# Projections in an unbroken order beside attention, with the rank product four steps later and two projections beside each output projection

**Profile.** How to read it: one execution, slowest core, us unless ns; L and a number is a source line. 1 busy time by engine, 2 the same in 40 slices (tenths; PEclk the granted TensorE clock), 3 DMA queues, 4 the chain that set the end, 5 groups by cost and what they waited for, 6 DMA issues and landing times.

```text
span 1414.2 us, 25976 instructions
## 1 busy us (share of the span) xinstructions
PE 1239.7 (88%) x8965; PEld 1125.0 (80%) x8965; DVE 763.0 (54%) x2145; ACT 475.0 (34%) x1083; POOL 461.5 (33%) x579
## 2 busy tenths in 40 slices
PE   2677999999999999999999999989881699999991
PEld 1566888888988888888888888878771689999991
DVE  4386264674574575557547446565553345555554
ACT  0343543543242344234234234223220323333330
POOL 5540232432362263254235235235253011121110
PEclk9877996996696697689669669666755899999996
DMA  8401000000000000000000000000004831111128
GB/s 175 86 27 44 9 1 1 10 2 9 13 14 9 11 16 9 9 16 11 1 16 11 9 3 16 9 4 15 9 18 102 189 102 42 39 39 42 39 66 240
DMA packets 62965, 52.58 MB, mean 37 GB/s; under 512 B 29071, under 2 KB 57220, under 8 KB 62869
## 3 DMA queue, kind: packets, MB, share of 16 engines
q1 hardware_dynamic: 42003, 35.90, 10.2%
q0 software_dynamic: 11024, 12.83, 3.4%
q10 hardware_dynamic: 9842, 2.57, 0.9%
HBM read 32.69 MB, written 18.48 MB: 36 GB/s over the span
## 4 chain that ended last, share of the span: by engine, by line
PE 70%; DVE 14%; DMA 6%; issue 4%; ACT 2%; POOL 2%; ACTq 1%; DVEq 0%; SPq 0%; POOLq 0%
PE bank L1372 13%; PE bank L1443 8%; PE s_pair L1546 8%; PE bank L1479 7%; PE bank L1558 6%; PE bank L1429 6%; PE bank L1490 5%; PE s_pair L1416 3%; PE s_pair L1412 3%; PE bank L1494 2%; DMA y_d<-y_row,xt 2%; PE bank L1513 1%; DVE score L1148 1%; DMA xt<-xs_d 1%; DVE txt_h L1005 1%
## 5 line engine op out<-in xcount | busy, mean ns | idle before, releaser
L729 POOL TENSOR_TENSOR score<-score,smax 96x384 f32<-96x384 f32 x192 | 160.8, 838 | 407.4 <-DVE smax L1151 406.3
L1443 PE MATMUL bank<-v,eT 96*96 96x65 f32 (+1 forms) x1536 | 190.7, 268 | 0.6 <-ACT eT L868 0.6
L1443 PEld LDWEIGHTS bank<-v,eT 96*96 96x96 f32 x1536 | 184.1, 201 | 2.9 <-ACT eT L868 0.9
L868 ACT COPY eT<-bank 96x384 f32<-96x384 f32 x192 | 91.2, 475 | 231.8 <-PE bank L1429 231.8
L1546 PE MATMUL s_pair<-xT,w_now 96*128 96x128 f32 (+1 forms) x1296 | 156.4, 277 | 3.2 <-DVE w_now L464 1.8
L1546 PEld LDWEIGHTS s_pair<-xT,w_now 96*128 96x128 f32 (+1 forms) x1296 | 154.6, 194 | 3.8 <-DVE xT L1262 3.8
L782 POOL DMA_INDIRECT y_d<-y_row,xt x54 | 51.9, 962 | 248.6 <-DVE y_row L1285 248.6
L1429 PE MATMUL bank<-ident,score 96*96 96x96 f32 x768 | 121.5, 290 | 1.7 <-ACT score L873 1.7
L1558 PE MATMUL bank<-w_now,hidT 128*128 128x192 f32 x648 | 117.4, 332 | 0.0
L710 POOL TENSOR_TENSOR ln_rstd<-ln_var,neg_half 96x1 f32<-96x1 f32 (+2 forms) x72 | 48.9, 681 | 208.9 <-DVE ln_var L1191 114.2
L1151 DVE TENSOR_REDUCE smax<-score 96x4 f32<-96x384 f32 x192 | 105.4, 549 | 6.6
(11 more groups left out here) (240 smaller groups left out, 2321.1 us busy)
## 6 DMA issues: line engine op xcount, KB each, us to landing
experts_w<-in_L_ffn_w SPq DMA_DIRECT2D x16, 576.0 KB
xt<-xs_d SPq DMA_DIRECT2D x54, 97.0 KB, 1.9
r_d<-r_out SPq DMA_DIRECT2D x8, 279.0 KB
txt_d<-txt_h SPq DMA_DIRECT2D x22, 84.0 KB, 1.7
h_in<-txt_d SPq DMA_DIRECT2D x8, 231.0 KB
last_r<-r_d SPq DMA_DIRECT2D x3, 576.0 KB, 7.6
last_ya<-y_d SPq DMA_DIRECT2D x3, 576.0 KB, 8.7
last_yb<-y_d SPq DMA_DIRECT2D x3, 576.0 KB, 7.1
```

The lines of the kernel that those rows point to most:

```text
L729: pool.tensor_tensor(score[:, k % 4], score[:, k % 4], smax[:, k % 4].unsqueeze(2).broadcast_to([SL, UH, SL]), ALU.subtract).then_inc(s["s ...
L868: act.copy(eT[:, k % 2, :], t_bank[k % 2][0:SL, 0:UH * SL]).then_inc(s["et_out"], 1)
L1443: ins = pe.matmul(z_bank[k % 2][0:SL, h * w:(h + 1) * w], eT[:, k % 2, at * SL:(at + 1) * SL], v, start=True, stop=True)
```

**Old kernel.**

| | before |
|---|---|
| median time | 1413.28 us (1407.27 to 1414.42, 3 runs) |
| profiled execution | 1415.96 us, span 1414.2 us |
| mean granted clock of TensorE | 0.805 |
| TensorE matmul busy | 1239.7 us (88%), 8965 |
| VectorE busy | 763.0 us (54%) |
| ScalarE busy | 475.0 us (34%) |
| GpSimd busy | 461.5 us (33%) |

**Computes.**

```python
h = concat([tok(x), txt(...)], axis=1)                    # 32 x 93 x 192
n = _layernorm(h)
q, k, v = n @ W_Q + b_Q, n @ W_K + b_K, n @ W_V + b_V     # 12 heads x 64
z = softmax(causal(q @ k.T / 8)) @ v
h = h + z @ W_O + b_O
# feed-forward block, on ln(h)
x = _layernorm(h)
y = _ln(x, ln1); q, k, v = y @ qkv_w                      # 12 heads x 16
x = x + softmax(q @ k.T / 4) @ v @ proj_w + proj_b
h2 = _ln(x, ln2); logits = h2 @ gate_w + gate_b
wts, sel = top_k(logits, 2); wts = softmax(wts)
res = sum_e cw[:, e] * (gelu(h2 @ w1[e] + b1[e]) @ w2[e] + b2[e])
out = h + x + res
```

**Change tried.** No arithmetic changes. (1) The 20 wide products of the next group go 1, 1, 1, 0, 0, 2 to the six steps of each sequence, the two beside the output projection `wo`; before, they stood one to a step in places 2 to 21. (2) The turns `nT` of a group are made a round earlier, in places 20 and 21, so `nT` and `nT_lo` have two buffers, `h_in` three, and `r_out` one. (3) `zT`, `yT` and `qk2` come one step later after their sequence, and so does the normalisation `NORM1`. (4) The statistics of `ln0` move from place 14 to 6 and its normalisations from 19 to 12. (5) The rank product comes three steps later, routing stage 4 four steps later, and the scatter three. The other edits of the diff give buffers their new index.

```diff
@@ -84,11 +84,12 @@
 ROUND = G * PER
 
 
-AFTER = {"zT": 9, "wo": 11, "yT": 13, "qk2": 14, "v2": 16, "z2T": 28, "pj": 30, "h2T": 33}
-NORM1, NORM3 = AFTER["wo"] + 1, AFTER["pj"] + 1
+AFTER = {"zT": 10, "wo": 11, "yT": 14, "qk2": 15, "v2": 16, "z2T": 28, "pj": 30, "h2T": 33}
+NORM1, NORM3 = AFTER["wo"] + 2, AFTER["pj"] + 1
 GATE = PER * (G - 1) + AFTER["h2T"] + 1
-EX, RANK, SCATTER = GATE + 2, GATE + 4, GATE + 6
-RES, STATS0, NORM0 = 2, 14, 19
+EX, RANK, SCATTER = GATE + 2, GATE + 7, GATE + 9
+WIDE = (1, 1, 1, 0, 0, 2)
+RES, STATS0, NORM0, TURN0 = 2, 6, 12, 20
 STEPS = PER * (B - G) + SCATTER + TOPK * G
@@ -123,14 +124,14 @@
 def fills_of(t):
 
     if t < 0:
-        return projections(0)
+        return projections(0)[:-2] + [("nT", 1, 0), ("nT", 1, 1)] + projections(0)[-2:]
     n, place = divmod(t, ROUND)
     wide = []
     if n + 1 < NG:
-        if place < 2:
-            wide = [("nT", n + 1, place)]
-        elif place < 2 + len(projections(0)):
-            wide = [projections(n + 1)[place - 2]]
+        first = place // PER * sum(WIDE) + sum(WIDE[:place % PER])
+        wide = projections(n + 1)[first:first + WIDE[place % PER]]
+    if n + 2 < NG and 0 <= place - TURN0 < 2:
+        wide += [("nT", n + 2, place - TURN0)]
     own = []
     for what, after in AFTER.items():
         q = seq_at(t, after)
@@ -207,8 +208,8 @@
         neg_half = sb("neg_half", [SL, G])
         from_end = sb("from_end", [SL, E])
         dest0 = sb("dest0", [SL, G, TOPK])
-        h_in = sb("h_in", [SL, 2, G, D])
-        nT = sb("nT", [HALF + 1, 2, GT])
+        h_in = sb("h_in", [SL, 3, G, D])
+        nT = sb("nT", [HALF + 1, 2, 2, GT])
         v1 = sb("v1", [SL, 2, G, HEADS, DH1 + 1])
         v2 = sb("v2", [SL, 2, HEADS, DH2 + 1])
         runsum = sb("runsum", [SL, E])
@@ -234,10 +235,9 @@
 
         scope[0] = weights_scope
         kT = sb("kT", [128, 2, PAIRS, GT])
-        nT_lo = sb("nT_lo", [HALF, 2, GT])
+        nT_lo = sb("nT_lo", [HALF, 2, 2, GT])
         n0 = sb("n0", [SL, G, D])
 
-        filler = sb("filler", [128, 4 * KP + KP // 128 * D + 2 * KP + 4 * D - 2 * PAIRS * GT - 2 * GT - G * D])
 
 
         text_scope = ctx.enter_context(ExitStack())
@@ -280,7 +280,7 @@
         y0 = sb("y0", [SL, 2, D])
         n1_pb = sb("n1_pb", [SL, G, D])
         x2 = sb("x2", [SL, 2, D])
-        r_out = sb("r_out", [SL, 2, G, D])
+        r_out = sb("r_out", [SL, G, D])
         yT = sb("yT", [HALF, 2, 2, SL])
         h2T = sb("h2T", [HALF, 2, GT])
         qT = sb("qT", [128, 2, PAIRS, GT])
@@ -324,7 +324,7 @@
             patchT_done patchT_out img_done img_ready img_stored
             f1_ready f1T_done f1T_ready merge_done blend_half merged sines_copied f2T_done f2T_ready feat_done gelu_done seg_chain text_ready
             text_stored0 text_stored1 attn_w_loaded attn_vec_ready qkv_w_loaded weights_split nT_hi
-            h_loaded0 h_loaded1 res_ready n1pb_ready
+            h_loaded0 h_loaded1 h_loaded2 res_ready n1pb_ready
             fill_done fill_free0 fill_free1 score_done score_out smax_done shifted exp_done et_done et_out pv_done zinv_done z_out
             r_ready r_stored0 r_stored1 route gap_ready ex_ready  pos_ready rows_copied scattered0 scattered1 counts_done tables
             tables_ready tails_stored0 tails_stored1 spare_stored zero_rows_ready attn_end moe_ones
@@ -530,10 +530,10 @@
 
             def load_h(n):
 
-                at_least(sp, s["ln0_norm"], (n - 1) * G)
-                at_least(sp, s["res_ready"], (n - 1) * G)
-                sp.dma_start(h_in[0:N_PATCH, n % 2], img_d.rearrange("(b s) d -> s b d", s=N_PATCH)[:, n * G:(n + 1) * G, :]).then_inc(s[f"h_loaded{n % 2}"], 16)
-                sp.dma_start(h_in[N_PATCH:S, n % 2], txt_d.rearrange("(b s) d -> s b d", s=S_TXT)[:, n * G:(n + 1) * G, :]).then_inc(s[f"h_loaded{n % 2}"], 16)
+                at_least(sp, s["ln0_norm"], (n - 2) * G)
+                at_least(sp, s["res_ready"], (n - 2) * G)
+                sp.dma_start(h_in[0:N_PATCH, n % 3], img_d.rearrange("(b s) d -> s b d", s=N_PATCH)[:, n * G:(n + 1) * G, :]).then_inc(s[f"h_loaded{n % 3}"], 16)
+                sp.dma_start(h_in[N_PATCH:S, n % 3], txt_d.rearrange("(b s) d -> s b d", s=S_TXT)[:, n * G:(n + 1) * G, :]).then_inc(s[f"h_loaded{n % 3}"], 16)
 
             def store_text(i, p):
                 if (at := tile_at(i, p, 5)) is not None:
@@ -557,13 +557,13 @@
 
             def store_r(n):
                 sp.wait_ge(s["r_ready"], (n + 1) * G)
-                sp.dma_start(r_d.rearrange("(b s) d -> s b d", s=S)[:, n * G:(n + 1) * G, :], r_out[0:S, n % 2]).then_inc(s[f"r_stored{n % 2}"], 16)
-
-            for n in range(2, NG + 3):
+                sp.dma_start(r_d.rearrange("(b s) d -> s b d", s=S)[:, n * G:(n + 1) * G, :], r_out[0:S]).then_inc(s[f"r_stored{n % 2}"], 16)
+
+            for n in range(3, NG + 4):
                 if n < NG:
                     load_h(n)
-                if n >= 3:
-                    store_r(n - 3)
+                if n >= 4:
+                    store_r(n - 4)
 
 
             store_tails(sp, 0)
@@ -758,8 +759,8 @@
                 if q is not None:
                     n, g = divmod(q, G)
                     evacuated(pool, "pj", q)
-                    at_least(pool, s[f"r_stored{n % 2}"], n // 2 * 16)
-                    pool.tensor_tensor(r_out[:, n % 2, g], x2[:, q % 2], h_res[:, q % (2 * G)], ALU.add).then_inc(s["r_ready"], 1)
+                    at_least(pool, s[f"r_stored{(n + 1) % 2}"], (n + 1) // 2 * 16)
+                    pool.tensor_tensor(r_out[:, g], x2[:, q % 2], h_res[:, q % (2 * G)], ALU.add).then_inc(s["r_ready"], 1)
                     pool.wait_ge(s["ln3_norm"], q + 1)
                     at_least(pool, s[f"scattered{n % 2}"], n // 2 * (16 * TOPK * G))
                     pool.tensor_copy(rows[:, n % 2, 1, g, 0:D], rows[:, n % 2, 0, g, 0:D]).then_inc(s["rows_copied"], 1)
@@ -1204,8 +1208,11 @@
                         affine_copy(*filled(dve, *label), h2T[:, :, g * SL:(g + 1) * SL], g2col, b2col)
 
                 n, place = group_at(t, GATE)
-                if n is not None and place < 5:
+                if n is not None and place < 4:
                     route(n, place)
+                n, place = group_at(t, RANK + 1)
+                if n is not None and place == 0:
+                    route(n, 4)
 
                 n, place = group_at(t, STATS0)
                 if n is not None and n + 2 < NG and place < G:
@@ -1457,15 +1464,15 @@
                         high, low = (wq_hi, wq_lo) if what == "q" else (wk_hi, wk_lo)
                         cols = slice(c * 128, (c + 1) * 128)
                         for c in range(2):
-                            ins = in_parts(bank[:, 0:GT], [(high[:, c, cols], nT[0:HALF, c, :]), (low[:, c, cols], nT[0:HALF, c, :]),
-                                                           (high[:, c, cols], nT_lo[:, c, :])], c == 0, c == 1)
+                            ins = in_parts(bank[:, 0:GT], [(high[:, c, cols], nT[0:HALF, n % 2, c, :]), (low[:, c, cols], nT[0:HALF, n % 2, c, :]),
+                                                           (high[:, c, cols], nT_lo[:, n % 2, c, :])], c == 0, c == 1)
                     elif what == "v":
                         g, h = label[2], label[3]
                         own, cols = slice(g * SL, (g + 1) * SL), slice(h * 6 * DH1, (h + 1) * 6 * DH1)
                         for c in range(2):
                             rows_c = slice(0, HALF + c)
-                            ins = in_parts(bank[0:SL, 0:6 * DH1], [(nT[rows_c, c, own], wv_hi[rows_c, c, cols]), (nT[rows_c, c, own], wv_lo[rows_c, c, cols]),
-                                                                   (nT_lo[:, c, own], wv_hi[0:HALF, c, cols])], c == 0, c == 1)
+                            ins = in_parts(bank[0:SL, 0:6 * DH1], [(nT[rows_c, n % 2, c, own], wv_hi[rows_c, c, cols]), (nT[rows_c, n % 2, c, own], wv_lo[rows_c, c, cols]),
+                                                                   (nT_lo[:, n % 2, c, own], wv_hi[0:HALF, c, cols])], c == 0, c == 1)
                     elif what == "zT":
                         q, h = n, label[2]
                         pe.wait_ge(s["z_out"], ORDER["a", q, UN - 1] + 1)
```

More of the change, by code:

```diff
@@ L549, in load_first_group @@
                 sp.wait_ge(s["attn_pool_consts"], 1)
-                for n in range(2):
+                for n in range(3):
                     load_h(n)
@@ L701, in _ @@
             link(pool.memset(runsum[:], 0.0))
-            link(pool.tensor_copy(nT[HALF:HALF + 1, 1, :].bitcast(F32R).rearrange("p (a b) -> p a b", b=128),
-                                  ones_first[0:1, :].unsqueeze(1).broadcast_to([1, GT // 128, 128])))
+            for par in range(2):
+                link(pool.tensor_copy(nT[HALF:HALF + 1, par, 1, :].bitcast(F32R).rearrange("p (a b) -> p a b", b=128),
+                                      ones_first[0:1, :].unsqueeze(1).broadcast_to([1, GT // 128, 128])))
```

(33 more changed lines are left out.)

**After the run.** The edit cost 1.7% of the run time.

| | before | after |
|---|---|---|
| median time | 1410.28 us (4 runs, 1402.2 to 1414.42) | 1434.45 us (4 runs, 1424.61 to 1438.6) |
| ratio, 95% interval | | 1.0168 [1.0107, 1.0229] |
| profiled execution | 1415.96 us, span 1414.2 us | 1424.61 us, span 1422.8 us |

The kernel became 1.7% slower (1.1 to 2.3%). The profiled execution of after is its fastest, so the traces show 8.6 of the 24 us. Medians here are taken over all runs, while ratios and their intervals leave out runs more than 1.5% above the fastest of the same kernel.

What follows compares the result with a forecast made beforehand. TensorE was taken to bound the attention stage, its clock averaging 0.76. Losing one clock drop per round saves 75 us, losing both 150; weighed three to two, 85 us came off, giving 1328 us (1250 to 1395).

Steps and rivals of the forecast that it cites:

- the floor: Attention stage: TensorE busy about 111 us of a 115 us round, clock averaging 0.76; about 87 us at 1.00 throughout.
- the second fall goes: Clock drop after the 580 us slice, where VectorE is busy 4.65 us of 5; its removal saves about 15 us in five rounds, 75 us.
- should get through the routing unnoticed: VectorE beside routing: moving ln1's normalisation and the last routing stage later, with two wide products behind the output projection, should hide its work.
- The first fall: Clock drop at a round's start, after TensorE waits 0.90 us for nT_lo; its removal would save 13 us more in six rounds.
- the weights given: About three to two for saving only 75 us over saving 150 us in all; 85 us taken off.
- a new 0.7 us wait at a round's start: A round's first scores directly follow the last v product, an exposed wait that cost 0.7 us at the stage's start.
- The counter case: Strongest way to the other side: v wait keeps the round-start clock drop, short steps open waits; near 1450 us; slower 0.05.
- a third fall per round: Another clock drop from waits opened by new short steps without wide products: 13 us times six.

**Why the prediction was wrong.**

It said 1328 us (1250 to 1395), faster; measured were 1434 us, slower by 1.7%. What it said of the floor was right: TensorE bounds the attention stage, and its granted clock, 2.4 GHz or 1.2, sets the time of a round.

- **The main cause, which the prediction missed.** It took the last routing stage's move to four steps later as pure relief for VectorE. But stage 4 is also what frees the PSUM bank of the rank product. In the kernel before, product and reader stood in the same step. The change put the product at the end of place 11 and its reader at the end of VectorE's place 12, while TensorE's wide product in place 12 wants that bank: a wait of 1.33 us in each of five rounds, and a stretch of 27 to 31 us at 1.2 GHz behind it. With the reader alone moved into the product's own step the kernel took 1348.0 us instead of 1434.45, 4.6% faster than before. Of these 86 us only 6.7 are the wait; nearly all the others are clock. The later rank product given to the kernel before alone made it 1490.71 us in the median (three runs from 1488.98 to 1494.98, one of 1428.75), beside 1417.32 for the kernel before; with its reader in the same step as well, 1404.37 (1372.8 to 1437.08).

- **The step of the sum that failed: "the second fall goes", 75 us, because VectorE "should get through the routing unnoticed".** It did not go, in no version that was profiled. The normalisation of `ln1` moved only from the third routing stage's step into the fourth's, and the statistics of `ln0` were moved into the same steps: VectorE is busy for 4.66 us of 5 in the slices of 445 and 450 us, as before (4.65 and 4.63). The wait for the score behind routing stages 2 and 3 grew from 1.46 us to 2.01 us. The statistics' share in it can be read as 0.75 us: in the fifth of the routing rounds, where there is no later group to take statistics of, the same wait is 1.26 us. No run put the statistics back alone. The fall behind the wait stayed, at 17 to 20 us instead of 27, and two more were added to it, behind the rank bank and at place 20, where a turn waits 0.92 us for yT's copy. They raised three of the five routing rounds from 116 to 126 us.

- **The first fall did go, against the weights given.** The prediction held it likelier (three to two) that a new 0.7 us wait at a round's start would keep the fall. The wait came (0.6 us in each round), and in no trace with it did the clock fall there. The round without routing went from 98 to 86 us. So the rest of the change is a gain: with the rank product, its reader and the scatter put back it takes 1356.29 us, 3.8% faster than before. With only the reader mended the 1348.0 us even lie inside the predicted range, but through the first fall, which was held likelier to stay, and not through the second.

- **The counter case was near in number, and by luck.** It named a third fall per round, near 1450 us, from waits that the steps without wide products would open. Its own terms do not give 1450: 13 us in six rounds on top of 1413 are 1491, or 1416 if the second fall goes. The thin steps make small waits (0.24 us, twice, at place 4, before the gate product), and a stretch of 7 us at 1.2 GHz follows in four of the five routing rounds; but with all of these steps in place and the rank bank freed in time the granted clock over the routing rounds was 0.88, against 0.77 before the change.

- **Place 20 is half settled.** Moving the two turns `nT` from places 20 and 21 behind the output projection took 31 us off, 1434.45 to 1403.62, level with the kernel before. So either mend alone takes away the loss; the gain needs the rank bank. With the waits at place 20 left alone and only the rank bank mended, the clock fell behind one of the four and stayed at 1.00 behind three. An estimate of the split, from the stretches read in windows of 1 us and half the clock in them: those behind the rank bank add up to 146 us over the five rounds, so about 73 us and the 6.7 us of waiting; at place 20 three stretches of 17 us became one, about 17 us. Together that is 97 us, where the traces differ by 94 (608 and 514). What one fall does to the next was not isolated.

**What to carry to other kernels.**

When a product moves later in a fixed order of steps, move its reader with it: a reader is also the release of the bank, and the wait shows at the next product that takes that bank, not at the one that moved. Look for the pair "product, reader" in each engine's program before moving either, and put the reader ahead of that engine's bulk work or in the product's own step. Where the granted clock of the stage is below 1.00, count a new wait of a microsecond not as its length but as what the clock may lose behind it (here 8 to 15 us, from stretches of 17 to 31 us at half the clock), and look at which waits the trace shows a fall behind.

**What the runs showed of the hardware.**

- Granted clock and waits are not bound one to one. Two kernels whose TensorE waited 28.1 and 28.5 us over the same five rounds of work took 608 and 522 us, at 0.74 and 0.88. The fall came behind the wait of 1.33 us in all five routing rounds of after and behind the one of 2.01 us (1.26 us in the fifth) in all five, never behind the one of 0.6 us at the rounds' starts. Behind 0.92 us at place 20 it came in three rounds of four in after and in one of four in the version with the reader in the product's own step. Length alone does not decide: the kernel before has a fall of 27 us behind a wait of 0.69 us at 217 us.
- The same wait in the same part of the program can have a fall behind it in one execution and none in another. A wide product's wait of 0.94 us for nT_lo, about 157 us into the span, left the clock at 1.00 in the trace of before; in that of the kernel before with a later rank product and its reader in one step, where nothing has been changed up to there, 34 us at 0.50 followed. Single executions of that version lie from 1373 to 1437 us.
- The clock can stay down while TensorE is kept busy: in after the slice from 480 to 485 us has TensorE busy for 5.00 of 5 us at 0.50, within a stretch of 31 us.
- The Trainium skill, "TensorE: Matmul & The Clock Gate", section "A second HAM failure mode: psum-queue depth-cycling", says of another kernel that frequent short idle times of TensorE between groups of matmuls, as it cycles through PSUM banks, make the clock swing between its two levels. The traces here agree in kind, with single waits in place of frequent ones: the bank wait of 1.33 us had 27 to 31 us at 0.50 behind it, although TensorE was busy on both sides.
